# Gate products behind the Silu alone, and the last layer's first product with stationary tokens, in a fused four-layer kernel

## The chip, the cores and the metric

The kernel runs on one NeuronCore of a Trainium2 chip. The metric is the device time of one execution in microseconds. A profiled execution also has a span, from its first recorded instruction to its last.

The engines are TensorE (PE; its weight loads are listed apart as PEld), VectorE (DVE), ScalarE (ACT), GpSimd (POOL) and SyncE (SP, which issues the transfers). Each runs its own queue in the written order, and they meet only at semaphores.

## The reference

The input x has 64 batches of 64 tokens with 256 features, all in float32; a condition of 64 numbers belongs to each batch. Four layers follow one another. Cut to what matters:

```python
x = L0(x)                      # conditioned norm, gated feed-forward, quantised hidden row
a = attention(ada_rmsnorm(x))  # layer 1: 16 heads of 16 features, within a batch
x = x + a_alpha * a
h = ada_rmsnorm(x)
x = x + f_alpha * ((silu(h @ gate_w.T) * (h @ hidden_w.T)) @ out_w.T + out_b)   # 256 -> 1024 -> 256
down = relu(einsum('bld,bnd->bln', x, Wd_b) + bd)   # layer 2: Wd_b is 128 x 256, one for each batch
x = x + einsum('bln,bdn->bld', down, Wu_b) + bu     # Wu_b is 256 x 128, one for each batch
x = layernorm(x) * weight + bias                    # layer 3, over the 256 features
x = (x + tanh(cond @ lin_w.T + lin_b)) * weight + bias
```

`Wd_b` and `Wu_b` are the sum of a shared matrix and one that is generated from the batch's condition. The change touches the line with `silu` and the line with `relu`.

## The kernel before, in words

Everything is kept with features on the 128 partitions and tokens along the free dimension. x stays in on-chip memory the whole time, as two halves of 128 features. The 4096 tokens make eight **chunks** of 512 tokens (eight batches of 64, `L` = 64) and sixteen **units** of half a chunk.

The program has two parts. The first computes layer 0 and generates the adapter weights of layer 2, which go to scratch memory in DRAM. The second part is `schedule_a` (L639): first four filling units, then units 4 to 19, then `close`. Its order is written out by hand for each engine, in a function `it` for each (TensorE from L2022, ScalarE from L1126, VectorE some lines below L1560). In one unit `it` interleaves:

- the attention of the next unit (projections, scores, weights) and of the one before (weighing, normalization, output product), in units up to 16;
- the norm of a chunk (`mean` at L1916 averages over features with TensorE; ScalarE takes the root);
- half of the gated feed-forward of an earlier chunk, in every unit from 4 to 19: four **tiles** of 128 hidden features;
- in units 17, 18 and 19 layers 2 and 3 of finished chunks: chunks 0 and 1, then 2 and 3, then 4, 5 and 6. `close` does chunk 7.

TensorE has eight banks of accumulators. Banks 0 and 1 hold the feed-forward's products, bank 2 (`r0`) the mean, attention projections and outputs, bank 3 (`r1`) the projections and later the last layer's first product, banks 4 to 7 the scores.

**The gated feed-forward.** A matrix and a vector are each split into a high and a low part, so that one product is three matmuls (helper `product`, lines L389 to L391). `gate_value(c, m)` makes for a tile the gate product in bank 0 and then the value product in bank 1, each of two halves of features, so twelve matmuls. ScalarE's `silu` (L1005) reads bank 0 into `f_g`. VectorE's `gated_ff` (L1442) multiplies bank 1 by `f_g` into `f_h`, and counts it in the semaphore `f_mult`. ScalarE's `high` (L1012) and VectorE's `low` (L1447) split `f_h` into `f_hi` and `f_lo`, from which `feed_output` makes the output product after four tiles. Ahead of the gate product of tile n TensorE waits:

```python
if n > 0:
    pe.wait_ge(f_mult, n)
```

**Attention's end.** VectorE's `normalize(u, pair)` takes a reciprocal (`rso`, L1419) and multiplies (`o_n`, L1423), twice in a unit; ScalarE's `o_part` (L996) then copies `o_n` to `o_hi`, and the output product follows. The keys of the next unit are copied by ScalarE (`kB`, L954) and their rest by VectorE (L1378), between `norm_n` (L1472) and the value projection.

**Layers 2 and 3 of a chunk c.** `down_last(c)` makes the first product: for each of the eight batches two halves of features, with the batch's `wd` (128 columns) as the stationary operand and its 64 tokens moving (L1982). ScalarE's `relu` (L1108) takes bank 3 to `narrow`, where the 128 adapter features lie on the partitions. `widen` (L1996) transposes x plus a bias into banks 4 and 5, so that tokens lie on the partitions; `up_last` (L2006) adds the second product there, with 64 tokens of `narrow` stationary, two batches of a pair in different halves of the array's columns:

```python
mm = nc.tensor.matmul(bank[4 + i // 2][e * L:(e + 1) * L, i % 2 * D:(i % 2 + 1) * D], narrow[:, span(b, L)], wu[c % 2][:, b],
                      start=False, stop=True, skip_group_check=True, tile_position=(0, e * L))
```

VectorE takes statistics, `root_last` (L1123) and Newton steps give the layer norm's factor, `zn` (L1551) is the normalized chunk, `turn_back` (L2020) transposes it back, and VectorE writes `o` (L1560), which SP sends out. SP's loads of the next chunks' `wd` wait for `down_ready`, the end of a first product.

## Time and profile before

| what | value |
|---|---|
| median of 3 runs | 931.35 us (930.33 to 934.18) |
| profiled execution: its time | 934.3 us |
| profiled execution: its span | 932.8 us |
| TensorE matmuls busy | 852.5 us (91%) |
| TensorE weight loads busy | 643.3 us (69%) |
| VectorE busy | 689.4 us (74%) |
| ScalarE busy | 494.9 us (53%) |
| GpSimd busy | 423.6 us (45%) |
| moved by transfers | 73.46 MB, mean 79 GB/s |
| mean granted TensorE clock | 0.98 |

Busy time is the time in which an engine executes, so waits in its queue are not in it. The chain that ended last is followed back from the last instruction: at each step to whatever released it, or to the instruction ahead of it on its engine. A row of a timeline gives the start, the length and, in brackets, the idle time ahead of an instruction and what ended it. Matmuls are pipelined: one that is recorded with 0.40 us begins some 0.23 us behind the one ahead. A matmul of full float32 operands goes as two passes, each counted in the rows: 16 matmuls of `down_last` are `x32`.

### The profile page before, as it was taken

Reading aid. Unit: us, or ns where it says so; the run is one execution under the profiler, and the core shown is the slowest. Engines: PE = TensorE matmul, PEld = TensorE weight load, DVE = VectorE, ACT = ScalarE, POOL = GpSimd, SP = SyncE. Lnnn points to the kernel's source line nnn. Section 1 sums busy time; section 2 is a strip of 40 time slices with the busy share of each in tenths; the row PEclk is TensorE's granted clock in tenths of the full one; section 3 lists DMA queues with packets and bytes.
Section 4 is the critical chain, followed back from the end, with each engine's and each line's share of the span. In section 5 each row is a group of like instructions: output and inputs, shape, how many; then the busy total and the mean of one; then the engine's idle time right before and its main releaser. Section 6 shows DMA issues by size and latency. Waiting matters only on the chain. (4 is left out here: it accounts for less than half of the span.)

```text
span 932.8 us, 22078 instructions
## 1 busy us (share of the span) xinstructions
PE 852.5 (91%) x9081; PEld 643.3 (69%) x9106; DVE 689.4 (74%) x885; ACT 494.9 (53%) x697; POOL 423.6 (45%) x279
## 2 busy tenths in 40 slices
PE   4889999999999977876999999999999998899997
PEld 3656666666666635654777778778787876778785
DVE  6576786967869895796788878888788764465556
ACT  4534353443535425754877668776687564364351
POOL 1361331213312362567577776777767556241100
PEclk9989999999999998987999999999999999999999
DMA  9413333342334335100000000000000000786571
GB/s 301 137 53 117 92 114 115 96 131 91 117 111 128 104 116 205 33 14 13 2 13 14 13 13 2 14 14 13 13 2 14 13 14 2 172 179 156 149 182 67
DMA packets 59787, 73.46 MB, mean 79 GB/s; under 512 B 20720, under 2 KB 45296, under 8 KB 59120
## 3 DMA queue, kind: packets, MB, share of 16 engines
q1 hardware_dynamic: 59696, 72.15, 27.8%
q8 instruction: 69, 1.13, 0.5%
q14 instruction: 22, 0.18, 0.1%
HBM read 46.57 MB, written 21.36 MB: 73 GB/s over the span
## 5 line engine op out<-in xcount | busy, mean ns | idle before, releaser
L389 PE MATMUL bank<-norm_hi,ff_hi 128*128 128x512 f32 x256 | 111.3, 435 | 13.3 <-DVE f_h L1442 11.8
L879 ACT ACTIVATE g<-bank 128x512 f32<-128x512 f32 x64 | 38.3, 599 | 152.3 <-PE bank L391 152.3
L391 PE MATMUL bank<-norm_hi,ff_lo 128*128 128x512 f32 x256 | 101.9, 398 | 0.0
L390 PE MATMUL bank<-norm_lo,ff_hi 128*128 128x512 f32 x256 | 101.8, 398 | 0.0
L1218 DVE TENSOR_TENSOR h<-bank,g 128x512 f32<-128x512 f32 x64 | 44.2, 691 | 75.3 <-PE bank L391 75.0
L764 POOL TENSOR_TENSOR pT_lo<-pr,pT_hi 128x1024 bf16<-128x1024 f32 x32 | 80.6, 2522 | 25.8 <-ACT pT_hi L988 25.8
L391 PE MATMUL bank<-norm_hi,k_lo 128*128 128x512 f32 (+1 forms) x256 | 87.0, 340 | 0.0
L1442 DVE TENSOR_TENSOR f_h<-bank,f_g 128x512 f32<-128x512 f32 x64 | 43.9, 685 | 49.4 <-PE bank L391 41.0
L1447 DVE TENSOR_TENSOR f_lo<-f_h,f_hi 128x512 fp32r<-128x512 f32 x64 | 70.8, 1106 | 8.3 <-ACT f_hi L1012 8.3
L389 PEld LDWEIGHTS bank<-norm_hi,ff_hi 128*128 128x128 f32 x256 | 49.1, 192 | 32.7 <-DVE f_h L1442 17.2
L389 PE MATMUL bank<-norm_hi,k_hi 128*128 128x512 f32 x128 | 62.1, 485 | 4.8 <-DVE up_lo L401 2.4
L1696 PE MATMUL score<-raw_a,hsd 128*128 128x512 f32 x112 | 60.8, 625 | 4.8 <-ACT raw_b L890 4.8
L1005 ACT ACTIVATE f_g<-bank 128x512 f32<-128x512 f32 x64 | 38.4, 599 | 47.2 <-PE bank L391 46.9
L336 POOL TENSOR_TENSOR norm_sqs<-norm_sq 128x512 f32<-128x512 f32 x10 | 19.4, 1940 | 90.6 <-ACT norm_sq L330 90.6
L391 PEld LDWEIGHTS bank<-norm_hi,ff_lo 128*128 128x128 f32 x256 | 49.0, 191 | 11.4
L390 PEld LDWEIGHTS bank<-norm_lo,ff_hi 128*128 128x128 f32 x256 | 49.1, 192 | 10.9 <-issue 2.4
L1419 DVE RECIPROCAL rso<-bank 128x256 f32<-128x256 f32 x32 | 55.9, 1747 | 1.0 <-PE bank L1885 0.8
L361 POOL TENSOR_TENSOR norm_n<-norm_n,cv 128x1024 f32<-128x1024 f32 x9 | 18.1, 2007 | 84.6 <-DVE norm_n L349 84.6
L786 POOL TENSOR_TENSOR x<-x,f_ys 128x512 f32<-128x512 f32 x30 | 38.0, 1286 | 38.1 <-DVE f_ys L1460 30.9
L391 PEld LDWEIGHTS bank<-norm_hi,k_lo 128*128 128x128 f32 x256 | 49.0, 191 | 5.7
L389 PE MATMUL bank<-f_hi,out_hi 128*128 128x512 f32 x128 | 51.0, 398 | 1.6 <-DVE f_h L1442 1.6
L1261 DVE TENSOR_REDUCE mx<-h 128x512 f32<-128x4096 f32 x7 | 51.8, 7402 | 0.2
(230 smaller groups left out, 2537.7 us busy)
## 6 DMA issues: line engine op xcount, KB each, us to landing
raw_a<-in_genW SPq DMA_DIRECT2D x64, 256.0 KB
generated<-raw_b SPq DMA_DIRECT2D x32, 512.0 KB, 3.0
wd<-generated SPq DMA_DIRECT2D x16, 512.0 KB, 5.3
wu<-generated SPq DMA_DIRECT2D x16, 512.0 KB, 7.0
x<-in_xT SPq DMA_DIRECT2D x8, 512.0 KB, 13.1
vB<-vT SPq DMA_DIRECT2D x64, 64.0 KB
out_T<-o SPq DMA_DIRECT2D x16, 256.0 KB, 6.7
raw_a<-in_upT SPq DMA_DIRECT2D x4, 512.0 KB, 7.5
```

What stands on the lines that cost most here:

```text
L389: nc.tensor.matmul(out_, w_hi, hi, start=start, stop=False)
L390: nc.tensor.matmul(out_, w_hi, lo, start=False, stop=False)
L391: return nc.tensor.matmul(out_, w_lo, hi, start=False, stop=stop)
L764: nc.gpsimd.tensor_tensor(pT_lo[:, 2 * j:2 * j + 2].rearrange("p g i n -> p (g i n)"), pr[:, at], pT_hi[:, 2 * j:2 * j + 2].rearrange("p g ...
L879: nc.scalar.activation(g[:, m % 2], bank[2 * (m % 2)][:], ACT.Gelu).then_inc(g_ready, 1)
L1005: nc.scalar.activation(f_g[:], bank[0][:], ACT.Silu).then_inc(f_act, 1)
L1218: nc.vector.tensor_tensor(h[:, par, m], bank[2 * (m % 2) + 1][:], g[:, m % 2], ALU.mult).then_inc(h_ready, 1)
L1261: nc.vector.tensor_reduce(mx[:], h[:, par].rearrange("p m t -> p t m"), AX.X, ALU.max, apply_absolute_value=True).then_inc(mx_ready, 1)
L1419: nc.vector.reciprocal(rso[:].rearrange("p t n -> p (t n)"), o_bank[:, 256:512]).then_inc(o_rec, 1)
L1442: nc.vector.tensor_tensor(f_h[:, m % 2], bank[1][:], f_g[:], ALU.mult).then_inc(f_mult, 1)
L1447: nc.vector.tensor_tensor(f_lo[:, m % 4], f_h[:, m % 2], f_hi[:, m % 4].bitcast(F32), ALU.subtract).then_inc(f_low, 1)
L1696: nc.tensor.matmul(to, hsd[:], gin[:, s_par, half], start=True, stop=False)
```

## The change

**Gate products.** The gate product of tile n now waits for `f_act`, which ScalarE counts up when the Silu of the tile ahead has read bank 0. The wait for `f_mult` moves to the value product. Two moves go with it. In ScalarE's order, units without a next attention unit (15 and 16) have `o_part` behind the Silu of the third tile. In VectorE's order, unit 16 (`UNITS`) has the second `normalize` behind the second tile's multiplication.

**The first product of the last layer.** `down_last` now holds 64 tokens of x stationary and moves the batch's `wd` (128 columns). The result has the tokens of two batches on the partitions, in the two halves of bank 2 (`r0`). A new ScalarE copy, `take_rows`, brings it to `rows` (placed over `k0_hi`), and new transposes, `turn_down`, bring it to bank 3 in the old layout, where `relu` reads it. `relu` moves back in ScalarE's order, behind the next Silu. Chunk 0 has a wait of its own, for the root's read of the mean in bank 2 (`n_root`).

```diff
@@ ScalarE
                         def relu(c):
-                            act.wait_ge(down_ready, c + 1)
+                            act.wait_ge(narrow_ready, c + 1)
...
+                        def take_rows(c):
+
+                            act.wait_ge(down_ready, c + 1)
+                            if c > 0:
+                                act.wait_ge(narrow_ready, c)
+                            nc.scalar.activation(rows[:], r0[:], ACT.Copy).then_inc(rows_ready, 1)
...
                             if last:
-                                relu(last[0])
+                                take_rows(last[0])
                             if ff:
                                 c, m = ff[0], ff[1] * 4
                                 silu(c, m)
+                            if last:
+                                relu(last[0])
...
                                 widen(last[1])
-                                relu(last[1])
+                                take_rows(last[1])
                             if ahead:
                                 q_part(u + 1)
-                            if before:
+                            if before and ahead:
                                 o_part(u - 1)
                             if ff:
                                 silu(c, m + 2)
+                            if last:
+                                relu(last[1])
+                            if before and not ahead:
+                                o_part(u - 1)
@@ VectorE
-                            if before:
+                            if before and u < UNITS:
                                 normalize(u - 1, 1)
                             if ff:
                                 gated_ff(c, m + 1)
+                            if u == UNITS:
+                                normalize(u - 1, 1)
@@ TensorE
                             if n > 0:
-                                pe.wait_ge(f_mult, n)
+                                pe.wait_ge(f_act, n)
...
                             for off, done, to in ((0, f_gate, bank[0]), (FF, f_val, bank[1])):
+                                if off and n > 0:
+                                    pe.wait_ge(f_mult, n)
...
-                            for b in range(CB):
-                                tokens = span(c * CB + b, L)
+                            if c == 0:
+                                pe.wait_ge(n_root, len(chains) * 3 - 2)
+                            else:
+                                pe.wait_ge(rows_ready, c)
+                            for i in range(4):
                                 for k in range(HALVES):
-                                    mm = nc.tensor.matmul(bank[3][:, span(b, L)], wd[:, c % 2, k, b], x[:, k, tokens],
-                                                          start=(k == 0), stop=(k == 1))
+                                    for e in range(2):
+                                        b = 2 * i + e
+                                        mm = nc.tensor.matmul(r0[e * L:(e + 1) * L, span(i, P)], x[:, k, span(c * CB + b, L)], wd[:, c % 2, k, b],
+                                                              start=(k == 0), stop=(k == 1), tile_position=(0, e * L))
                             mm.then_inc(down_ready, 1)
+
+                        def turn_down(c):
+
+                            pe.wait_ge(rows_ready, c + 1)
+                            for i in range(4):
+                                mm = nc.tensor.transpose(r1[:, span(i, P)], rows[:, span(i, P)], ident[:])
+                            mm.then_inc(narrow_ready, 1)
...
                             if last:
+                                turn_down(last[0])
                                 widen(last[0])
                                 up_last(last[0])
```

`turn_down` stands ahead of `widen` in all four places, the third chunk of unit 19 and `close` included, and there `take_rows` stands directly ahead of `relu`. The new lines shift the numbers: L1916 becomes L1935, L1996 L2029, L2006 L2039, L1005 L1007, L1442 L1459; the new product is L2008 and the new transposes are L2016.

How the instructions stand now is shown at three places.

TensorE's queue at the start of unit 17, before: the mean, the first product of chunk 0, and the gate and value products of the unit's first two tiles around `widen` and `up_last`. In brackets are the semaphores an instruction waits for: `a_onorm` is the attention's normalization, `b_wd0` the load of `wd`, `b_xb` the biased x, `b_relu` the ReLU, `f_done` the finished feed-forward.

```order
L1916 MATMUL bank<-norm_y,mean 128x512 [waits a_ysc,n_sum]
L1982 MATMUL bank<-x,wd 128x64 [waits a_onorm,f_done,b_wd0]
L1982 MATMUL bank<-x,wd 128x64 x15
L389 MATMUL bank<-norm_hi,ff_hi_237 128x512 [waits f_scaled,f_mult]
...
L1996 MATMUL score<-ident,xb 128x128 [waits a_sexp,b_xb]
L1996 MATMUL score<-ident,xb 128x128 x7
L2006 MATMUL score<-wu_56,narrow 64x256 [waits b_relu,b_wu0]
L2006 MATMUL score<-wu_56,narrow 64x256 x7
L389 MATMUL bank<-norm_hi,ff_hi_237 128x512 [waits f_mult]
```

The same place of the changed kernel, on TensorE (`n_root` counts ScalarE's steps of the norm, the read of the mean among them; `b_rows` is `take_rows`):

```order
L1935 MATMUL bank<-norm_y,mean 128x512 [waits a_ysc,n_sum]
L2008 MATMUL bank<-wd,x 64x128 [waits a_onorm,n_root,f_done,b_wd0]
L2008 MATMUL bank<-wd,x 64x128 x15
L389 MATMUL bank<-norm_hi,ff_hi_237 128x512 [waits f_scaled,f_act]
...
L389 MATMUL bank<-norm_hi,ff_hi_237 128x512 [waits f_mult]
...
L2016 MATMUL bank<-ident,rows 128x128 [waits b_rows]
L2016 MATMUL bank<-ident,rows 128x128 x3
L2029 MATMUL score<-ident,xb 128x128 [waits a_sexp,b_xb]
L2029 MATMUL score<-ident,xb 128x128 x7
L2039 MATMUL score<-wu_56,narrow 64x256 [waits b_relu,b_wu0]
```

The product's count stays at 16, its moving operand goes from 64 to 128 columns, and it has one wait more. The gate product waits for `f_act`, the value product, six rows further, for `f_mult`. Four transposes stand ahead of `widen`.

ScalarE's queue in unit 15, around the third tile's Silu, before and then after (`f_hi` is the high part of the tile ahead):

```order
L1012 ACTIVATE f_hi<-f_h 128x512 [waits f_out,f_mult]
L996 ACTIVATE o_hi<-o_n 128x512 [waits a_y,a_onorm]
L1005 ACT_TABLE_LOAD [waits f_mult]
L1005 ACTIVATE f_g<-bank 128x512 [waits f_gate]
L1012 ACTIVATE f_hi<-f_h 128x512 [waits f_out,f_mult]
```

```order
L1014 ACTIVATE f_hi<-f_h 128x512 [waits f_out,f_mult]
L1007 ACT_TABLE_LOAD [waits f_mult]
L1007 ACTIVATE f_g<-bank 128x512 [waits f_gate]
L998 ACTIVATE o_hi<-o_n 128x512 [waits a_y,a_onorm]
L1014 ACTIVATE f_hi<-f_h 128x512 [waits f_out,f_mult]
```

The copy `o_hi` moved behind the Silu and its table load.

VectorE's queue in unit 16, first two tiles, before and then after (`rso` and `o_n` are the two instructions of `normalize`):

```order
L1442 TENSOR_TENSOR f_h<-bank,f_g 128x512 [waits f_low,f_act,f_val]
L1419 RECIPROCAL rso<-bank 128x256 [waits a_onorm,a_o]
L1423 TENSOR_TENSOR o_n<-bank,rso 128x2x128 [waits a_ol,a_orec]
L1447 TENSOR_TENSOR f_lo<-f_h,f_hi 128x512 [waits f_high]
L1419 RECIPROCAL rso<-bank 128x256 [waits a_onorm,a_o]
L1423 TENSOR_TENSOR o_n<-bank,rso 128x2x128 [waits a_ol,a_orec]
L1442 TENSOR_TENSOR f_h<-bank,f_g 128x512 [waits f_low,f_act,f_val]
L1447 TENSOR_TENSOR f_lo<-f_h,f_hi 128x512 [waits f_high]
```

```order
L1459 TENSOR_TENSOR f_h<-bank,f_g 128x512 [waits f_low,f_act,f_val]
L1436 RECIPROCAL rso<-bank 128x256 [waits a_onorm,a_o]
L1440 TENSOR_TENSOR o_n<-bank,rso 128x2x128 [waits a_ol,a_orec]
L1464 TENSOR_TENSOR f_lo<-f_h,f_hi 128x512 [waits f_high]
L1459 TENSOR_TENSOR f_h<-bank,f_g 128x512 [waits f_low,f_act,f_val]
L1436 RECIPROCAL rso<-bank 128x256 [waits a_onorm,a_o]
L1440 TENSOR_TENSOR o_n<-bank,rso 128x2x128 [waits a_ol,a_orec]
L1464 TENSOR_TENSOR f_lo<-f_h,f_hi 128x512 [waits f_high]
```

The second normalization moved behind the second tile's multiplication.

## Rows read from the trace of the kernel before

**Rows 1.** The chain that ended last, shares of the span by line.
```profile
by line: PE bank L389 6.7%; PE bank L391 6.0%; PE bank L390 6.0%; issue 2.7%; PE bank L1982 2.6%; DVE rso L1419 1.9%; PE score L2006 1.4%; DVE f_h L1442 1.0%; PE score L1818 0.7%; PE score L1996 0.7%; DVE mxs L1395 0.5%; PE score L2020 0.5%
```

**Rows 2.** Busy time by stretch.
```profile
core 0: us, PE busy (x) PEld busy (x) DVE busy (x) ACT busy (x) POOL busy (x), PEclk, DMA share, GB/s
...
468.30:758.30 290.00, 283.00 (x4597) 232.10 (x4602) 238.28 (x249) 197.80 (x263) 204.19 (x124) 1.00 0.07 12
...
810.90:911.20 100.30, 98.73 (x628) 81.73 (x627) 56.19 (x145) 47.61 (x66) 17.15 (x12) 1.00 0.72 165
...
775.30:778.70 3.40, 3.40 (x9) 2.61 (x8) 1.36 (x2) 0.89 (x2) 2.48 (x2) 0.51 0.00 0
```

**Rows 3.** TensorE's waits, 434 to 815 us; total, times, longest.
```profile
PE bank L389 <- DVE f_h L1442: 11.8, 18, 2.2
```

**Rows 4.** Timeline of TensorE, 672 to 703 us; start, length, what, idle before.
```profile
685.01 0.28 PE L391 MATMUL bank<-norm_hi,k_lo 128*128 128x256 f32 x1
685.63 0.50 PE L389 MATMUL bank<-norm_hi,ff_hi 128*128 128x512 f32 x1 [0.35 <-DVE f_h L1442]
...
690.08 0.50 PE L389 MATMUL bank<-norm_hi,ff_hi 128*128 128x512 f32 x1
...
692.95 0.32 PE L389 MATMUL bank<-qkvo_hi,norm_hi 128*128 128x256 f32 x1
```

**Rows 5.** Timeline of ScalarE, then of VectorE, 672 to 704 us.
```profile
688.65 0.60 ACT L1005 ACTIVATE f_g<-bank 128x512 f32<-128x512 f32 x1
...
689.95 1.22 DVE L1472 TENSOR_TENSOR norm_n<-x,norm_nt 128x1024 f32<-128x1024 f32 x1
691.42 1.41 DVE L1378 SCALAR_TENSOR_TENSOR kB<-bank,parity,kB 128x512 bf16<-128x512 f32 x2 [0.26 <-ACT kB L954]
```

**Rows 6.** Unit 15: timeline of ScalarE, then of TensorE.
```profile
771.61 0.63 ACT L996 ACTIVATE o_hi<-o_n 128x512 fp32r<-128x512 f32 x1
...
773.55 0.60 ACT L1005 ACTIVATE f_g<-bank 128x512 f32<-128x512 f32 x1
...
774.98 0.51 PE L389 MATMUL bank<-norm_hi,ff_hi 128*128 128x512 f32 x1 [2.18 <-DVE f_h L1442]
...
779.43 0.28 PE L389 MATMUL bank<-o_hi,qkvo_hi 128*128 128x256 f32 x1
```

**Rows 7.** Unit 16: timeline of TensorE.
```profile
795.05 0.39 PE L391 MATMUL bank<-norm_hi,ff_lo 128*128 128x512 f32 x1
797.21 0.50 PE L389 MATMUL bank<-norm_hi,ff_hi 128*128 128x512 f32 x1 [1.77 <-DVE f_h L1442]
...
801.00 0.50 PE L389 MATMUL bank<-norm_hi,ff_hi 128*128 128x512 f32 x1 [0.78 <-DVE f_h L1442]
```

**Rows 8.** Chain that ended last, 811 to 835 us, chunk 0; start, length, what.
```profile
811.08 0.86 PE bank L1916 x2
811.94 3.52 PE bank L1982 x32
815.46 0.28 PE bank L389
...
818.28 0.88 PE score L1996 x8
819.16 1.88 PE score L2006 x16
821.04 0.43 PE bank L389
```

**Rows 9.** Timeline of TensorE's weight loads, 818 to 821.2 us.
```profile
819.09 1.49 PEld L2006 LDWEIGHTS score<-wu,narrow 128*64 128x64 f32 x16 [0.17 <-issue]
```

**Rows 10.** Timeline of ScalarE, unit 17.
```profile
811.98 0.69 ACT L1031 ACTIVATE norm_mse<-bank,eps 128x512 f32<-128x512 f32 x1 [1.64 <-PE bank L1916]
815.49 0.69 ACT L1108 ACTIVATE narrow<-bank,vec 128x512 f32<-128x512 f32 x1 [2.83 <-PE bank L1982]
```

**Rows 11.** Timeline of TensorE, after 900 us.
```profile
919.55 1.06 PE L1996 MATMUL score<-ident,xb 128*128 128x128 f32 x8 [0.96 <-DVE zn L1551]
```

More of the change, by code:

```diff
@@ L608, in layer0_attention @@
                 narrow = place("narrow", [P, T], F32, G_AT)
+                rows = over(k0_hi, "rows", [P, T], F32)
+                rows_ready, narrow_ready = sem("b_rows"), sem("b_narrow")
                 xb_ready, down_ready, relu_ready, ident_ready, up_ready = sem("b_xb"), sem("b_down"), sem("b_relu"), sem("b_ident"), sem("b_up")
@@ L1181, in it @@
                             if last and len(last) > 2:
+                                take_rows(last[2])
                                 relu(last[2])
@@ L1187, in close @@
                             widen(CHUNKS - 1)
+                            take_rows(CHUNKS - 1)
                             relu(CHUNKS - 1)
@@ L2059, in it @@
                                 turn_back(last[0])
+                                turn_down(last[1])
                                 widen(last[1])
@@ L2073, in it @@
                                 turn_back(last[1])
+                                turn_down(last[2])
                                 widen(last[2])
@@ L2079, in close @@
                             down_last(CHUNKS - 1)
+                            turn_down(CHUNKS - 1)
                             widen(CHUNKS - 1)
```

## The prediction, made before the changed kernel ran

> **What bounds the kernel now.** I read the chain of waits first, then the busy time by stretch, then who waits for whom, then the timeline of one repeating unit engine by engine. The chain [rows 1] names TensorE products ahead of everything: three lines of the product helper hold 19% of the span between them, against 2% for the largest VectorE line. The table of stretches [rows 2] shows how full TensorE is: 283.0 of 290.0 us in the ten steady attention units 5 to 14, and 98.7 of 100.3 us in units 17 to 19, where the last layer's chunks run. So TensorE's own work, or its few waits, has to shrink for the end to move. The wait list [rows 3] names the largest wait: 18 times, 11.8 us in all, a gate product (line 389) stood behind VectorE's multiplication f_h (line 1442). The change aims at these waits and at the 3.52 us that one first product of the last layer takes on TensorE [rows 8].
>
> The profiled execution took 934.3 us, 2.95 above the median of the three runs (931.35). I make the sum against 934.3 and carry the difference over. What a measurement here can tell from no change is about 0.5%, 4.7 us.
>
> **Part A, gate products behind the Silu.** The gate product of a tile writes bank 0, which only the Silu reads; the value product writes bank 1, which the multiplication reads. Now the gate product goes once the Silu is through, and only the value product, 1.4 us behind it, waits for the multiplication.
>
> *Steady units.* In the unit at 672 us [rows 4] the last matmul before the third gate product starts at 685.01 and takes 0.12 at its pace; the gate product starts at 685.63, 0.50 late. The fourth starts at 690.08, some 0.15 late. The Silus that they now need ended earlier: that of the third tile at 688.65 + 0.60 = 689.25 [rows 5], so the fourth gate product finds it done. TensorE would gain 0.65 per unit. But the value projection behind them (start 692.95) needs kB's low part, which VectorE wrote from 691.42 to 692.83 [rows 5]. Of that only the 0.26 spent waiting for ScalarE's kB can go, because ahead of it stands norm_n, which ended at 691.17 and hangs on nothing that TensorE does sooner. With the 0.12 between kB's end and the projection's start, at most 0.38 is passed on; I take **0.35**. The bounds are 0 (see the second rival) and 0.65. For units 4 to 14, eleven of them: 3.9 us (0 to 7.2). Scores, mean and the x-additions follow the projection and move along with it.
>
> *Unit 15.* Its fourth gate product starts at 774.98 after 2.18 idle [rows 6]. The chain is ScalarE's: o_hi at 771.61 (0.63), a table load, the Silu 773.55 to 774.15, and 0.83 later, behind f_h, the gate. The change puts o_hi behind that Silu (−0.6) and f_h out of the way (−0.8, less 0.1 for the handoff that stays): 1.3 us. After the idle stretch the granted clock was 0.51, the lower level of 1.2 GHz, for 3.4 us [rows 2], and gate and value took 774.98 to 779.43 = 4.45 where the same pair elsewhere takes 690.08 to 692.95 = 2.87. With an idle stretch of about 1.8 us instead of 2.3 (in unit 16 1.93 idle was not followed by a drop, [rows 7]) I expect full clock: 1.6 us more. What o_hi delays is o_lo and the output product, three microseconds behind. Sum 2.9 (1.3 to 2.9).
>
> *Unit 16.* The gate product at 797.21 comes 1.93 after the last one ahead of it was through (795.05 + 0.23), the one at 801.00 stood idle 0.78, 0.94 by the pace [rows 7]. The first wait ran through VectorE's two normalizations, of which the second now stands behind the multiplication. Both waits go but for 0.1: 2.8 us (1.8 to 2.9).
>
> A: 3.9 + 2.9 + 2.8 = **9.6 us**, of which 8.0 is idle time and 1.6 clock.
>
> **Part B, stationary tokens.** Before, 16 products with 128-column weights and 64 moving tokens go as 32 passes in 3.52 us, 0.110 each [rows 8]. A moving column costs 0.43/512 = 0.84 ns (the mean, 512 columns, two passes in 0.86), so 64 columns need only 0.054: the weight load sets the pace. Now each load has 64 columns and each stream 128, and the two batches of a pair stand in different halves of the columns. The nearest row is up_last, with 64-column loads and 256-column streams in the same two halves: its 16 passes of 0.22 would be 3.5 us one by one and took 1.88. So pairs run side by side. A pair of 128-column streams is then 0.11, its two loads of half the columns 2 x 0.055 = 0.11: 16 x 0.11 = 1.76 us. Going into the half-array layout cost up_last 1.88 − 8 x 0.22 = 0.12, and the first product after it 0.43 instead of 0.28: 0.27 for both ways. The four transposes that turn the rows back cost 4 x 0.11 = 0.44 (widen: 8 in 0.88). Per chunk: 3.52 − 1.76 − 0.27 − 0.44 = **1.05 us** saved. The bounds: 1.3 if loads hide entirely and the switch costs nothing, −0.8 if pairs don't overlap.
>
> The loads of up_last were through at 819.09 + 1.49 = 820.58 [rows 9], its streams at 821.04 [rows 8], so loads ran under streams of the same rows of the array. The Trainium skill (TensorE: Matmul & The Clock Gate, "Part 3: Packing small matmuls") says that a weight load overlaps running matmuls only where the row group differs, which it doesn't here. By that rule a pair would take stream plus two loads, 0.22, and part B would lose. The row goes against the rule, and I go by the row; it stays a rival.
>
> What covers the handoffs: ScalarE's copy of the rows (0.69, as relu [rows 10]) lies under the 2.8 us of gate and value behind the product. relu now waits for the four transposes and takes 0.69, while widen's 0.88 runs on TensorE: just covered, and without that cover each chunk would pay 0.7. Behind the waiting relu ScalarE holds f_hi and the next Silu (in unit 17 also the norm's root with its table load); the gate product that needs that Silu comes two products later. ScalarE is busy 47.6 of 100.3 us there [rows 2] and gets 8 x 0.69 more. VectorE's order is the same; it has a microsecond less slack before the turning back. SP's loads of the next weights wait for the first product's end, which only comes sooner.
>
> Chunks 1 to 6: 6 x 1.05 = 6.3. Chunk 0 pays a new wait: bank 2 now holds the rows, so its product waits until ScalarE has read the mean out of it, 811.98 to 812.67 [rows 10]. That is 0.73 behind the mean's end at 811.94 [rows 8], plus the 0.12 of a handoff, plus some 0.1 because an unwaited product enters while the mean still drains: 0.95, and 1.05 − 0.95 = 0.1. Chunk 7 lies in the tail, where widen waits for VectorE's zn with TensorE 0.96 idle [rows 11]: product, copy and turn fit, and the extra turn of chunk 6 costs 0.1 there. B: 6.3 + 0.1 − 0.1 = **6.3 us**.
>
> **Sum.** 9.6 + 6.3 = 15.9: 934.3 − 15.9 = 918.4 for an execution like the profiled one, 915.5 against the median. The slow-clock stretch may be absent from the median run; for that I add 0.5: **916 us**.
>
> **Rivals.**
> *Pairs in turn.* Streams or loads of the two halves don't overlap when streams are short: 32 x 0.11 = 3.5, per chunk 0.7 more than before, 4.2 for six chunks, 1.65 for chunk 0 and 0.8 in the tail, B = +6.7. With A: 931.35 − 9.6 + 6.7 = 928.5, within the 0.5%. Against it: up_last's 1.88. Chance 0.09.
> *Nothing passed on.* In the steady units POOL's sum ahead of the mean, which TensorE already waits for, or VectorE's chain takes back the whole 0.35: 3.9 less, 920. For it: TensorE's early start must pass through kB, mean and the norm. Chance 0.13.
> *More passed on.* kB moves with TensorE and 0.65 per unit survives: 912.5. Chance 0.10.
> *Half clock in the last stage (slower).* The chunk now holds 20 transposes instead of 16 and fewer product passes; if the granted clock then falls to 1.2 GHz in units 17 to 19, each fall costs what unit 15 shows, 1.6 us. Ten falls eat up the gain; two in each of seven chunks, 22 us, give 931.35 − 15.9 + 22.4 = 938. Against it: the clock is granted in full for 810.9 to 911.2 [rows 2] with the transposes already in it. Chance 0.05.
> That the change doesn't do what it says I exclude: the waits stand in the instruction order, one on f_act ahead of the gate, one on f_mult ahead of the value product.
>
> **Numbers.** My case, 916, has 0.63 and by itself 912 to 920. The two rivals beside it (920, 912.5) lie inside or at its edge. From 909 to 925 all but the pairs in turn (0.09), the half clock (0.05) and a few hundredths is taken in. Faster by over 0.5% (below 926.7): 0.63 + 0.13 + 0.10 = 0.86. Within 0.5%: 0.09. Slower: 0.05.
>
> **What would show it.** In the profile after: waits of line 389 for f_h before 815 us fall from 11.8 to about 1; the steady unit goes from 29.0 (290.0/10) to some 28.65 us, with a small new wait of the value projection for kB; no half-clock stretch near 775; the first product takes 1.8 to 2.0 us and 0.44 more for the turn; chunk 0 shows TensorE idle 0.9 behind the mean's read. I am wrong on B if a first product still takes over 3 us or up_last waits for relu; wrong on A if the unit stays at 29 us.

## The result, and the profile after

The changed kernel took 919.81 us, the median of four runs (917.15 to 921.37), beside 932.76 for the kernel before (930.33 to 934.73). The ratio is 0.9859, with a 95% interval from 0.9821 to 0.9898. Two later comparisons of the same kernel gave 0.9855 (0.9827 to 0.9883) and 0.9838 (0.9814 to 0.9862). The forecast was 916, with a range from 909 to 925.

The profiled execution took 921.37 us, with a span of 919.7. To see where the time went, I take marks that both traces have: the starts of ScalarE's Silu in a unit (64 in all), the start of the last mean on TensorE (unit 17), and the end. The differences between marks, in us:

| stretch | before | after | difference | forecast |
|---|---|---|---|---|
| first Silu of unit 4 to first Silu of unit 15 | 318.25 | 313.91 | −4.34 | −3.9 |
| to the first Silu of unit 16 | 27.41 | 24.90 | −2.51 | −2.9 |
| to the mean of unit 17 | 22.18 | 19.34 | −2.84 | −2.8 |
| to the fourth Silu of unit 17 (chunks 0 and 1) | 24.24 | 23.70 | −0.54 | −1.15 |
| to the fourth Silu of unit 18 (chunks 2 and 3) | 32.56 | 30.56 | −2.00 | −2.1 |
| to the fourth Silu of unit 19 (chunks 4 and 5) | 32.57 | 30.55 | −2.02 | −2.1 |
| to the end (chunks 6 and 7) | 32.09 | 32.34 | +0.25 | −0.95 |
| all | 489.29 | 475.30 | −13.99 | −15.9 |

The first Silu of unit 4 starts at 443.51 before and at 444.40 after: 0.89 of the gain is taken back in a part that the change doesn't touch. That start lies anywhere from 440.76 to 446.05 in the fourteen profiles of this study, while three profiles of the changed kernel need 475.30, 475.56 and 475.29 from there on. So most of the spread between the profiles arises ahead of unit 4, and the stretches above can be read to a tenth or two (the end of a span is printed to a tenth). One unit stands out: from the first Silu of unit 7 to that of unit 8 the kernel before took 29.49 us, where units 5, 6 and 8 took 29.05 to 29.09. About 0.4 of the 4.34 us of the first row comes from that.

The wait list of TensorE, 434 to 815 us, of the changed kernel, where before stood f_h with 11.8 [rows 3]:

```profile
PE bank L389 <- ACT f_g L1007: 3.2, 2, 1.7
PE bank L389 <- DVE kB L1395: 2.6, 10, 0.6
PE bank L1935 <- POOL norm_y L795: 2.3, 8, 0.3
...
PE bank L389 <- DVE f_ys L1480: 1.2, 1, 1.2
...
PE bank L2008 <- ACT norm_mse L1033: 0.9, 1, 0.9
```

The waits for f_h are gone. Two waits for the Silu itself stay (units 4 and 15), and the new wait for kB has come in all ten steady units, about a quarter of a microsecond each (0.6 in one), as forecast. The timelines of one steady unit of the changed kernel show how; they answer to [rows 4, 5]. VectorE's first, then TensorE's:

```profile
686.96 0.69 DVE L1459 TENSOR_TENSOR f_h<-bank,f_g 128x512 f32<-128x512 f32 x1
687.57 1.22 DVE L1489 TENSOR_TENSOR norm_n<-x,norm_nt 128x1024 f32<-128x1024 f32 x1
688.70 1.40 DVE L1395 SCALAR_TENSOR_TENSOR kB<-bank,parity,kB 128x512 bf16<-128x512 f32 x2
```

```profile
686.93 0.49 PE L389 MATMUL bank<-norm_hi,ff_hi 128*128 128x512 f32 x1
...
690.16 0.39 PE L389 MATMUL bank<-qkvo_hi,norm_hi 128*128 128x256 f32 x1 [0.23 <-DVE kB L1395]
```

The fourth gate product starts at 686.93 while f_h of the tile ahead is only beginning (686.96). VectorE then goes through norm_n and kB without a gap, and the value projection at 690.16 stands 0.23 behind kB. So VectorE sets the pace of this piece now.

In unit 15 one wait stays, for the Silu instead of f_h, and the granted clock behind it is full (timeline of TensorE; then busy time by stretch for the products behind the wait, columns as in [rows 2]):

```profile
770.25 0.50 PE L389 MATMUL bank<-norm_hi,ff_hi 128*128 128x512 f32 x1 [1.69 <-ACT f_g L1007]
```

```profile
770.00:774.00 4.00, 3.75 (x20) 3.22 (x21) 3.71 (x4) 1.95 (x4) 2.04 (x2) 1.00 0.00 0
```

The chain that ended last, at chunk 0, answers to [rows 8]:

```profile
802.28 0.87 PE bank L1935 x2
...
803.18 0.70 ACT norm_mse L1033
...
804.01 1.97 PE bank L2008 x32
805.98 0.43 PE bank L389
...
808.93 0.44 PE bank L2016 x4
809.37 0.87 PE score L2029 x8
810.24 1.95 PE score L2039 x16
...
815.14 1.90 PE bank L2008 x32
```

ScalarE's read of the mean stands in the chain between the mean and the product, the product takes 1.97 where 3.52 stood (that of chunk 1 1.90), the turn 0.44, and the first gate product behind the half-array layout 0.43.

The tail, in TensorE's timeline (before: [rows 11]), and the granted clock there:

```profile
903.72 0.66 PE L2016 MATMUL bank<-ident,rows 128*128 128x128 f32 x4 [1.42 <-ACT rows L1117]
904.91 1.41 PE L2029 MATMUL score<-ident,xb 128*128 128x128 f32 x8 [0.54 <-DVE zn L1568]
906.25 3.23 PE L2039 MATMUL score<-wu,narrow 128*64 128x256 f32 x16
```

```profile
905.30:908.30 3.00, 3.00 (x17) 1.87 (x16) 0.03 (x1) 0.00 (x0) 0.00 (x0) 0.53 0.02 5
```

TensorE idles 1.42 us for ScalarE's copy of the last chunk's rows and 0.54 for zn. Then the granted clock is 0.53 for three microseconds, the lower level of 1.2 GHz, and up_last takes 3.23 us instead of 1.95. That is where the tail's gain went.

### The profile page after: what moved, and what is told of

The parts are those of the page before. It is cut to its first block and busy times, and to the rows that moved or that the text cites. A ratio compares the mean times of both kernels' runs of the same rounds, so it can differ in the third digit from the quotient of the medians.

```text
span 919.7 us, 22165 instructions
## 1 busy us (share of the span) xinstructions
PE 843.3 (92%) x9113; PEld 631.8 (69%) x9138; DVE 688.6 (75%) x885; ACT 499.2 (54%) x705; POOL 422.9 (46%) x279
## 3 DMA queue, kind: packets, MB, share of 16 engines
q8 instruction: 70, 1.15, 0.5%
## 5 line engine op out<-in xcount | busy, mean ns | idle before, releaser
L389 PE MATMUL bank<-norm_hi,ff_hi 128*128 128x512 f32 x256 | 108.5, 424 | 5.1 <-ACT f_g L1007 3.2
L391 PE MATMUL bank<-norm_hi,ff_lo 128*128 128x512 f32 x256 | 100.0, 391 | 0.0
L1459 DVE TENSOR_TENSOR f_h<-bank,f_g 128x512 f32<-128x512 f32 x64 | 43.8, 684 | 30.1 <-PE bank L391 25.0
L1007 ACT ACTIVATE f_g<-bank 128x512 f32<-128x512 f32 x64 | 38.3, 598 | 35.3 <-PE bank L391 34.9
```

Of the source, the lines that this page charges most:

```text
L389: nc.tensor.matmul(out_, w_hi, hi, start=start, stop=False)
L391: return nc.tensor.matmul(out_, w_lo, hi, start=False, stop=stop)
L1007: nc.scalar.activation(f_g[:], bank[0][:], ACT.Silu).then_inc(f_act, 1)
L1459: nc.vector.tensor_tensor(f_h[:, m % 2], bank[1][:], f_g[:], ALU.mult).then_inc(f_mult, 1)
```

## The experiments

The theory after the first comparison: the two parts are independent; the gate products give 9.7 us and would give more if VectorE's kB came sooner; the rows give 1.0 us a chunk because neighbours in different halves run side by side; and what is missing of the forecast lies in the tail's clock (1.6 us) and in unit 17. The rivals stand with each run.

### The two parts alone

The first kernel is the one before with all edits of part A:

```diff
-                                pe.wait_ge(f_mult, n)
+                                pe.wait_ge(f_act, n)
...
+                                if off and n > 0:
+                                    pe.wait_ge(f_mult, n)
...
-                            if before:
+                            if before and ahead:
...
+                            if before and not ahead:
+                                o_part(u - 1)
...
+                            if u == UNITS:
+                                normalize(u - 1, 1)
```

> The kernel before with the gate products' edits alone (waits and both moves). Theory (the two parts are independent; the profiles put 9.7 us of the gain ahead of layer 2): 0.9896 of before, about 9.7 us less; the steady unit 28.6 us instead of 29.0, no half-clock stretch in unit 15, unit 16 2.8 us shorter, units 17 to 19 as before. Rival (the two parts only pay together, or layer 2 starts earlier and then waits for its weights): 3 to 6 us less, and TensorE idle ahead of a first product.

Measured: 923.89 us beside 931.75, ratio 0.9907 (0.9883 to 0.9931). By the marks, 479.64 us from unit 4 on, 9.65 less than before; from the mean of unit 17 on no stretch differs from that of before by more than 0.03 us. The theory holds.

The second is the changed kernel with those edits taken back:

```diff
-                                pe.wait_ge(f_act, n)
+                                pe.wait_ge(f_mult, n)
...
-                                if off and n > 0:
-                                    pe.wait_ge(f_mult, n)
...
```

> The changed kernel without the gate products' edits: only the first product with stationary tokens, copy and transposes. Theory (six middle chunks save 1.0 us each, chunk 0 loses what it waits for the read of the mean, the last chunk falls to half clock): 4 us less than before, 0.9955. Rival (the part saves 1.05 in seven chunks, and its loss in the profiled run came from the gate products' earlier start): 6 to 7 us less, with no half-clock stretch in the tail.

Measured: 926.47 us beside 931.75, ratio 0.9926 (0.9901 to 0.9950), 6.9 us less by the ratio. By the marks 483.00, 6.29 less (0.36 of it in the steady units, where nothing was changed; 0.27 of that in unit 7, the long one of the kernel before). Here I was wrong and the rival was nearer: the last stretch took 30.74 us instead of 32.34. The timeline of its tail:

```profile
911.22 0.66 PE L2010 MATMUL bank<-ident,rows 128*128 128x128 f32 x4 [1.42 <-ACT rows L1117]
912.41 1.06 PE L2023 MATMUL score<-ident,xb 128*128 128x128 f32 x8 [0.53 <-DVE zn L1566]
913.41 1.95 PE L2033 MATMUL score<-wu,narrow 128*64 128x256 f32 x16
```

The same two waits, 1.42 and 0.53, and no lower clock behind them: up_last takes 1.95. So the parts add up but for 1.6 us, and these are the tail's clock: 9.65 + 5.93 = 15.58 against 13.99 measured.

### The moves

The kernel before with the changed waits, but `o_part` and `normalize` left where they were:

```diff
-                                pe.wait_ge(f_mult, n)
+                                pe.wait_ge(f_act, n)
...
+                                if off and n > 0:
+                                    pe.wait_ge(f_mult, n)
```

> The gate products' waits alone, without the two moves (o_hi stays ahead of the Silu in unit 15, the second normalization ahead of the multiplication in unit 16). Theory: the steady units give their 4.3 us all the same; in unit 15 the gate waits for a Silu that is 0.6 us later, and in unit 16 the value product waits some 0.5 us for the multiplication: 1.1 us slower than with the moves, or 2.7 if the idle stretch in unit 15 is again followed by half clock. Rival (the moves carry what units 15 and 16 gained): 4 us or more slower than with the moves.

Measured: 925.24 us, ratio 0.9923 (0.9902 to 0.9943) to the kernel before. The steady units give 4.13 us (318.25 − 314.12). Unit 15 takes 26.74 instead of 24.97 with the moves, unit 16 20.02 instead of 19.33: 2.5 us slower by the marks, near the theory's upper value (1.35 by the medians, inside their spread). The wait in unit 15 is 2.19 us long again, and the lower clock follows it again (TensorE's timeline, and the stretch behind it):

```profile
770.84 0.50 PE L389 MATMUL bank<-norm_hi,ff_hi 128*128 128x512 f32 x1 [2.19 <-ACT f_g L1005]
```

```profile
770.50:775.00 4.50, 4.17 (x12) 3.32 (x13) 2.42 (x3) 1.51 (x3) 2.23 (x1) 0.68 0.00 0
```

So in unit 15 moving one copy of 0.63 us behind the Silu was worth 1.8 us, over a microsecond of it clock: the gate and value products behind the wait take 4.21 us here and 2.85 with the moves.

### Neighbours in one half

The changed kernel, with the product's loops turned round, so that eight matmuls of one half of the columns come first:

```diff
-                            for i in range(4):
-                                for k in range(HALVES):
-                                    for e in range(2):
+                            for e in range(2):
+                                for i in range(4):
+                                    for k in range(HALVES):
```

> The changed kernel with the first product's sixteen matmuls ordered by half: first the eight of the lower 64 columns of the array, then the eight of the upper. Same matmuls, no two neighbours in different halves. Theory (1.97 us comes from neighbours in different halves running side by side): 3.5 us for a first product, 1.5 more in each of seven chunks, 10 to 11 us slower than the changed kernel (918 to 920), so about as before. Rival (short streams and loads of half the columns are simply cheap, whatever their neighbour): 2.0 us for a first product, and the time of the changed kernel.

Measured: 926.91 us, ratio 0.9941 (0.9921 to 0.9962), about 7 us slower than the changed kernel. Four timelines: its product of chunk 1 and the loads for it, then the product of chunk 1 in the changed kernel, and the loads for chunk 0 there:

```profile
816.99 3.33 PE L2008 MATMUL bank<-wd,x 128*64 128x128 f32 x32
```

```profile
816.99 3.09 PEld L2008 LDWEIGHTS bank<-wd,x 128*64 128x64 f32 x32 [0.35 <-issue]
```

```profile
815.08 1.97 PE L2008 MATMUL bank<-wd,x 128*64 128x128 f32 x32
```

```profile
803.98 1.75 PEld L2008 LDWEIGHTS bank<-wd,x 128*64 128x64 f32 x32 [1.67 <-issue]
```

The same 32 passes take 3.33 us, 0.104 each, with neighbours in one half, and 1.97 with neighbours in different halves. So the order inside the product is worth 1.4 us a chunk, and the theory holds for the product, slightly shorter than I had put it. The whole came out lower than the 10 to 11 us expected: 7.3 by the marks, of which 2.2 lie in unit 17, 2.8 and 2.7 in units 18 and 19, and none at the end. There the longer product leaves a wait of only 0.69 us for the copied rows, the clock stays up (up_last 1.95 us), and the last stretch takes 32.1 us beside 32.34. With the turned loops part B would lose: chunks 2 to 5 take 33.37 and 33.27 us where before stood 32.56 and 32.57.

### VectorE's order in the steady unit

The changed kernel with norm_n behind kB:

```diff
-                            if j is not None:
-                                norm_scale(j)
                             if ahead:
                                 k_part(u + 1)
+                            if j is not None:
+                                norm_scale(j)
```

> The changed kernel with VectorE's norm_n (1.22 us) behind its part of kB instead of ahead of it. Theory (the steady unit now ends its wait on kB, which stands behind norm_n; 0.65 was there to gain and 0.38 came through): the waits for kB, 10 times and 2.6 us, go, the unit falls from 28.63 to some 28.4 us, 2 to 2.6 us less in all. Rival (kB waits for ScalarE's part, or the next unit's norm becomes late by the move): the unit stays or grows, and TensorE waits for norm_lo or norm_y instead.

Measured: 931.74 us, ratio 0.9983 (0.9964 to 1.0002): 11.6 us slower than the changed kernel. By the marks the steady units take 326.10 us instead of 313.91, more than before the change (318.25). The theory was wrong. TensorE's wait list names the reason, and GpSimd's timeline shows it, first in this kernel, then in the changed one:

```profile
PE bank L1935 <- POOL norm_y L795: 15.8, 9, 1.8
```

```profile
696.76 2.29 POOL L813 TENSOR_TENSOR norm_n<-norm_n,cv 128x1024 f32<-128x1024 f32 x1 [4.72 <-DVE norm_n L1489]
699.13 1.91 POOL L815 TENSOR_TENSOR norm_n<-norm_n,cv 128x1024 f32<-128x1024 f32 x1
700.99 1.75 POOL L778 TENSOR_TENSOR x<-x,yt 128x512 f32<-128x512 f32 x1
```

```profile
688.86 1.91 POOL L813 TENSOR_TENSOR norm_n<-norm_n,cv 128x1024 f32<-128x1024 f32 x1 [2.54 <-DVE norm_n L1489]
690.85 2.23 POOL L815 TENSOR_TENSOR norm_n<-norm_n,cv 128x1024 f32<-128x1024 f32 x1
694.11 1.67 POOL L778 TENSOR_TENSOR x<-x,yt 128x512 f32<-128x512 f32 x1 [1.03 <-DVE yt L1448]
695.74 3.13 POOL L766 TENSOR_TENSOR pT_lo<-pr,pT_hi 128x1024 bf16<-128x1024 f32 x1
698.83 1.27 POOL L795 TENSOR_TENSOR norm_y<-sq 128x512 f32<-128x512 f32 x1
```

The waits for kB are gone, as the theory said, but the mean now waits 1.78 us for norm_y in a unit instead of 0.29. GpSimd starts its queue when norm_n comes and works through to norm_y with a single gap of 1.03 us. A norm_n that is 1.4 us late uses up that gap and pushes norm_y, and the mean of the next unit with it. Behind one of the nine waits for norm_y the granted clock also fell, which makes that unit 1.6 us longer than the others (31.56 instead of 29.92; columns as in [rows 2]):

```profile
707.20:710.40 3.20, 3.20 (x7) 1.91 (x8) 3.13 (x3) 0.69 (x1) 3.20 (x3) 0.54 0.19 33
```

So in the steady unit VectorE's piece is held from both sides: kB behind norm_n stops the value projection, norm_n behind kB stops the mean.

### The tail's clock

The changed kernel once more, beside the next three:

> The changed kernel once more, beside the next three on the same chip. Theory: 0.986 of before. Its tail has two idle stretches of TensorE (1.42 and 0.54 us) ahead of the last widening; in its first profiled execution the granted clock then fell to the lower level for 1.6 us of extra time, in the kernel with the rows part alone the same stretches were not followed by a fall. Theory: the fall belongs to single executions, and the runs spread over some 2 us. Rival: it comes in every execution of this kernel.

Measured: 920.17 us beside 933.02, ratio 0.9855 (0.9827 to 0.9883). Its profile shows the lower clock in the tail again (last stretch 32.38 us).

Eight dummy matmuls where TensorE idles in the tail; they write a bank that nobody reads any more:

```diff
                             down_last(CHUNKS - 1)
+                            keep_warm(bank[0], 6)
                             turn_down(CHUNKS - 1)
+                            keep_warm(bank[0], 2)
                             widen(CHUNKS - 1)
```

> The changed kernel with eight dummy matmuls (128 x 512, bfloat16) into the free bank 0 where TensorE is idle in the tail: six behind the last first product, two behind its transposes. Nothing else changes. Theory (the fall of the clock follows the idle stretch): up_last of the last chunk takes 1.95 us in every execution, 1.6 us less than an execution with the fall, 0 to 1.6 less in the median. Rival (the fall comes from the rows themselves, not from the idle time): 3.2 us for that up_last again.

Measured: 918.61 us, ratio 0.9829 (0.9800 to 0.9858) to the kernel before. The last stretch takes 30.75 us, 1.6 less; the first six of its dummy matmuls (one record is missing) and its up_last in TensorE's timeline, and busy time by stretch there:

```profile
901.84 1.24 PE L1911 MATMUL bank<-sel,identb 128*128 128x512 bf16 x5 [0.16 <-issue]
...
905.29 1.95 PE L2039 MATMUL score<-wu,narrow 128*64 128x256 f32 x16
```

```profile
901.00:907.20 6.20, 5.92 (x49) 3.48 (x46) 3.50 (x12) 2.69 (x5) 0.00 (x0) 1.00 0.09 31
```

The rows and the turn are the same, only the idle time is filled, and the clock stays at the full 2.4 GHz. That is what the theory said, but one profile would not settle it, since the rows part alone had kept the clock up with the idle time unfilled. Two later kernels with the same dummy matmuls repeat it (up_last 1.95 us in both), while the changed kernel shows the fall in three profiles of three. The median moved by 1.6 too, but the intervals of the two kernels overlap; it is the traces that show it.

The other way to take the wait away: the last chunk alone in the old form (on the kernel with the banks exchanged, below).

```diff
...
+                            if c == CHUNKS - 1:
+                                for b in range(CB):
+                                    for k in range(HALVES):
+                                        mm = nc.tensor.matmul(r0[:, span(b, L)], wd[:, c % 2, k, b], x[:, k, span(c * CB + b, L)],
+                                                              start=(k == 0), stop=(k == 1))
+                                mm.then_inc(narrow_ready, 1)
+                                return
...
```

> The kernel with the banks exchanged and no dummy matmuls, but the last chunk's first product in the old form (features out, no copy, no transposes). Theory (the fall of the clock in the tail follows the wait for the copied rows, which this kernel does not have; the old product's 1.6 us more lie under the wait for zn): up_last of the last chunk takes 1.95 us, the time is that of the kernel with both mends to within 0.5 us. Rival (the fall comes with the stationary tokens of the chunks before, not with the last one's waits): 3.2 us for that up_last, 1 to 1.6 us slower.

Measured: 917.71 us, ratio 0.9847 (0.9820 to 0.9874); 472.94 us from unit 4 on, beside 472.77 of the kernel with both mends. TensorE's timeline of its tail:

```profile
896.04 3.79 PE L2004 MATMUL bank<-x,wd 128*128 128x64 f32 x32
900.46 1.06 PE L2035 MATMUL score<-ident,xb 128*128 128x128 f32 x8 [0.64 <-DVE zn L1567]
901.46 1.95 PE L2045 MATMUL score<-wu,narrow 128*64 128x256 f32 x16
```

The longer product costs nothing there, and in this profile, without the wait for the copy, the clock stays up.

### Chunk 0's wait, and the version with both mends

The banks of the last layer exchanged: rows to bank 3, the turned result to bank 2. The transposes, not the product, now wait for the read of the mean.

```diff
...
-                                        mm = nc.tensor.matmul(r0[e * L:(e + 1) * L, span(i, P)], x[:, k, span(c * CB + b, L)], wd[:, c % 2, k, b],
+                                        mm = nc.tensor.matmul(r1[e * L:(e + 1) * L, span(i, P)], x[:, k, span(c * CB + b, L)], wd[:, c % 2, k, b],
...
-                                mm = nc.tensor.transpose(r1[:, span(i, P)], rows[:, span(i, P)], ident[:])
+                                mm = nc.tensor.transpose(r0[:, span(i, P)], rows[:, span(i, P)], ident[:])
...
```

> The changed kernel with the two banks of the last layer exchanged: the rows go to bank 3, the turned result to bank 2, so that chunk 0's product no longer waits for the read of the mean (the transposes, 5 us later, do). Theory: TensorE's idle 0.87 us behind the mean of unit 17 goes, 0.9 us less or a little under it, if VectorE's chain behind chunk 0 does not take it back. Rival (the product waits for its weights or for the attention's last normalization as well): the idle time stays under another name.

Measured: 918.52 us, ratio 0.9836 (0.9807 to 0.9866). The stretch of unit 17 takes 22.75 instead of 23.70: 0.95 less, all of it kept. The product follows the mean at once:

```profile
803.76 1.02 PE L1935 MATMUL bank<-norm_y,mean 128*128 128x512 f32 x2
804.71 1.97 PE L2006 MATMUL bank<-wd,x 128*64 128x128 f32 x32
```

The changed kernel a third time, as the measure for the rest:

> The changed kernel a third time, as the measure for the next three on the same chip: 0.9855 of before. In both of its profiled executions so far the tail's idle stretches were followed by the lower clock.

Measured: 918.18 us beside 932.73, ratio 0.9838 (0.9814 to 0.9862), with the lower clock in its tail a third time (last stretch 32.40 us).

Both mends in one kernel (the exchanged banks and the eight dummy matmuls):

> The changed kernel with both mends: banks exchanged and eight dummy matmuls in the tail. Theory (chunk 0's wait and the tail's clock are separate): 0.95 us and up to 1.6 us off, 2 to 2.5 in all, 0.983 of before. Rival (what chunk 0 gains is taken back by VectorE's chain ahead of the turning back): 1.6 us at most.

Measured: 918.03 us, ratio 0.9846 (0.9821 to 0.9872). From unit 4 on 472.77 us, 2.5 to 2.8 less than the three profiles of the changed kernel, as the theory said. In the timed runs that can't be seen: the changed kernel's ratio on the same chip was 0.9838, and the spread ahead of unit 4 covers 2.5 us.

And with VectorE's f_lo behind the statistics in unit 17:

```diff
-                            if ff:
+                            if ff and not (last and last[0] == 0):
                                 low(c, m)
...
                                 statistics(last[0])
+                                if last[0] == 0:
+                                    low(c, m)
```

> The kernel with both mends, and in unit 17 VectorE's f_lo of the first tile behind the statistics of chunk 0 instead of ahead. Theory (f_lo waits for f_hi, which stands on ScalarE behind the delayed ReLU and the root, and so holds up the layer norm of chunk 0, for which the turning back waits a quarter of a microsecond at two of its four steps): the turning back of chunk 0 takes 1.0 us instead of 1.5, 0.5 us less in unit 17. Rival (the statistics wait for up_last just as long): no change.

Measured: 917.02 us, ratio 0.9842 (0.9813 to 0.9871). Unit 17 takes 22.58 us instead of 22.77 and the turning back of chunk 0 1.31 us instead of 1.51: 0.2 of the 0.5 forecast. The statistics came earlier, but then VectorE waited 0.86 us for ScalarE's root. From unit 4 on this is the shortest kernel, 472.51 us, 2.8 less than the changed one; by the timed runs alone it is not told apart from it.

## Why the prediction was right, and where it was not

**Steady units: right.** Forecast 3.9, measured 4.34. Ten of the eleven units gained 0.29 to 0.42, 0.36 in the mean beside a forecast of 0.35; unit 7 gained 0.80, because it had been 0.4 longer than its neighbours before. The bound was 0.38, and it was put by kB behind norm_n, and the run with the two exchanged shows that nothing more is to be had by that exchange.

**Unit 15: right in its terms, 0.4 too high in the sum.** Four rows of the timelines of ScalarE and TensorE place it: before, the unit's first Silu and the gate product at the next unit's start; after, that Silu and the first product behind the fourth gate and value pair:

```profile
761.75 0.60 ACT L1005 ACTIVATE f_g<-bank 128x512 f32<-128x512 f32 x1 [0.69 <-PE bank L391]
...
787.50 0.47 PE L389 MATMUL bank<-norm_hi,ff_hi 128*128 128x512 f32 x1 [0.88 <-DVE f_ys L1463]
```

```profile
758.31 0.60 ACT L1007 ACTIVATE f_g<-bank 128x512 f32<-128x512 f32 x1 [0.69 <-PE bank L391]
...
773.14 0.28 PE L389 MATMUL bank<-o_hi,qkvo_hi 128*128 128x256 f32 x1
```

The fourth gate product started 13.23 us behind that Silu (774.98, [rows 6]) and starts 11.94 behind it now (770.25): 1.29 earlier, forecast 1.3. The idle time ahead of it fell from 2.18 to 1.69, as the forecast had it (2.3 to 1.8 by the pace); the other 0.8 is the start of the idle time, which moved forward because a wait of 0.74 ahead of the third gate product went. The lower clock is gone: gate and value take 2.89 instead of 4.45. What the sum had left out is the next wait: the first gate product of unit 16 waits 1.21 us for f_ys where it waited 0.88, and takes 0.33 back. **Unit 16: right**, 2.84 for 2.8.

**The product: right.** Forecast 1.76 and 0.27 for the way in and out of the layout; measured 1.90 to 1.97 (in the chain) and 0.43 − 0.28 = 0.15 for the product behind it: 2.05 to 2.12 against 2.03. The turn took 0.44 as forecast. Chunks 2 to 5 saved 1.00 each, forecast 1.05. That pairs overlap, the point of the rival "pairs in turn", is shown by the run with neighbours in one half. There 32 streams of 128 columns take 0.104 each, about a stream's own length (128 x 0.84 ns), and the 32 loads lie in the same stretch (816.99 to 820.08, the streams to 820.32). So a load here runs under a stream of the same rows of the array even where the half is the same, and streams run side by side where the halves differ. The Trainium skill (TensorE: Matmul & The Clock Gate, "Part 3: Packing small matmuls") says that a load overlaps only where the row group differs; these two runs go against that part of it, and agree with its other statement, that tiles in different places of the array run concurrently.

**Chunk 0's wait: right**, 0.87 idle and 0.95 to be had, forecast 0.95. **Unit 17 beyond that: wrong by 0.5.** The step that failed is "VectorE's order is the same; it has a microsecond less slack before the turning back". The slack was not enough. ScalarE's relu waits for the transposes and holds the root, f_hi and the Silu behind it; VectorE's f_lo, statistics and Newton steps follow, and zn came so late that the turning back of chunk 0 took 1.53 us instead of 1.04. The rows, of VectorE and TensorE, before and then after:

```profile
820.69 1.35 DVE L1447 TENSOR_TENSOR f_lo<-f_h,f_hi 128x512 fp32r<-128x512 f32 x1 [1.67 <-ACT f_hi L1012]
...
830.16 1.04 PE L2020 MATMUL score<-ident,zn 128*128 128x128 f32 x8
```

```profile
813.25 1.37 DVE L1464 TENSOR_TENSOR f_lo<-f_h,f_hi 128x512 fp32r<-128x512 f32 x1 [3.59 <-ACT f_hi L1014]
...
819.83 1.53 PE L2053 MATMUL score<-ident,zn 128*128 128x128 f32 x8
```

Counted from the mean in the chain (811.08 before, [rows 8], 802.28 after), f_lo starts 1.4 us later and the turning back 1.5 us earlier. With the banks exchanged, so without chunk 0's wait, the turning back still takes 1.51. Moving f_lo gave back 0.2; then the root on ScalarE was next, and no run moved that, so this last link is read from the timelines alone.

**The tail: wrong by 1.2 us, and this is the largest miss.** The step that failed is "product, copy and turn fit". In time they do: the wait for zn comes after them, with 0.54 left of the 0.96. But TensorE, which before had 3.8 us of product there (in the timeline), now had 1.95 and then a wait of 1.42 us, and the clock fell. My rival "half clock in the last stage" had the price (1.6 a fall), but another reason, more transposes and fewer products, and another place, the chunks of units 17 to 19, where no fall came; it came at the end, where the change itself makes an idle stretch. Without the fall the tail would have saved 1.34 (32.09 − 30.75, the stretch with the dummy matmuls), more than the forecast 0.95.

So 15.9 was forecast and 13.99 came: 1.2 less in the tail (1.6 of clock, against 0.4 more than forecast), 0.6 less in unit 17, and 0.1 in all the rest. That the rest is so small is partly luck: unit 7's extra 0.4 makes up for the 0.4 missing in unit 15. Of the 3.8 us between the forecast of 916 and the median these are 1.9; the rest is of the size of the spread ahead of unit 4. The 0.5 us added because the slow-clock stretch of unit 15 might be absent from the median run found no support: all three profiles with that wait of 2.18 or 2.19 us show it.

**What stays open.** The same idle stretches in the tail (1.42 and 0.53 us) were followed by the lower clock in four of six profiles (the changed kernel three times, and with the banks exchanged), not with the rows part alone nor with norm_n behind kB. In the other eight profiles no wait there is longer than 0.96 us, and none shows the fall. So in these runs the fall never came without the long wait and not always with it; what else decides I have not shown. Nor do the dummy matmuls tell idle time apart from a lack of products, for they change both. The run with the turned loops, which issues the same instructions and waits 0.69 us, kept the clock up and speaks for the idle time, but it is one profile.

## What to carry to other kernels

After a cut on the bounding engine, look for the idle stretches that the cut itself makes: here one wait of 1.4 us cost nothing by itself and, in four of six profiles, 1.6 us by the clock, and eight dummy matmuls kept the clock up in all three profiles that had them. By the timed runs alone that gain is not told apart from the spread. Letting a product wait only for the last reader of its own bank pays until the next engine in line sets the pace; find that engine and its other customers beforehand, for here kB and norm_n on VectorE each had somebody waiting, and changing their order lost all that had been won. Products that fill half of the array's columns paid here only with neighbours in the queue in different halves.

## What the runs showed of the hardware that I had not expected

- The clock after idle time. The three profiles that wait 2.18 or 2.19 us in unit 15 (before, the rows part alone, the kernel without the moves) have the lower level behind it, the eleven that wait 1.66 to 1.69 have full clock there. Between them it went either way: with norm_n behind kB eight waits of 1.77 to 1.79 us were followed once by the lower level and seven times by the full clock. In the tail the same waits of 1.42 and 0.53 us were followed by the lower level in four of six profiles, with up_last at 2.6 to 3.4 us instead of 1.95.
- 32 passes with 64-column loads and 128-column streams take 1.97 us in the timeline with neighbours in different halves of the columns and 3.33 with neighbours in one half, at the same count and the same bytes.
